# Last layer of a graph network: loop term through diagonals, interleaved norms, loop weights gathered last

### What does this kernel compute?

```python
alpha = leaky_relu(a_src[row2] + a_dst[col2] + a_edge)      # edges, then one loop per node
attn  = exp(alpha - max_of_target) / sum_of_target
agg   = segment_sum(attn[:, :, None] * xp[row2], col2)      # xp = x @ W, 3 heads
y     = (agg + gat_bias) @ lin_W + lin_b
h     = layernorm(x + y) * ln_g + ln_b                      # inside the layer
out   = layernorm(x + h)                                    # of the stack
```

### What does the change do?

The loop weights are no longer gathered after 157 groups: all 208 groups are gathered first, then the weights of two pairs, and those of the others one pair at a time in the node part. ScalarE spreads each pair's loop weights over diagonals; TensorE multiplies the rows of x by them, which gives x transposed and scaled per head, and VectorE adds that to the sums before the fused weights are applied once. The transposes, the copy of x transposed, the loop product with the fused weights, the bias product and the loop term's six VectorE operations go away. GpSimd makes x plus the bias row and x plus the norm's shift row. On VectorE the second norm of a pair and the first norm of the next are interleaved. Stores of the output move from GpSimd to SyncE, behind the loads. Some semaphores are merged.

```diff
+        def pairs3(eng, body):
+
+            for q in range(2):
+                body(q, q // 2, q % 2)
+            with eng.Fori(1, NP // 2 - 1) as u:
+                for s in range(2):
+                    body(2 * u + s, u, s)
+            for q in range(NP - 3, NP):
+                body(q, q // 2, q % 2)
+
+        def behind(q, n):
+            return isinstance(q, int) and q + n >= NP
...
-        ps_l = [[ps[1 + 2 * s + k][0:TN, 0:HEADS * P] for k in range(TP)] for s in range(2)]
+        ps_l = [ps_all[:, 1 + 2 * s:1 + 2 * s + TP, 0:HEADS * TN].rearrange("p k (h n) -> p k h n", h=HEADS) for s in range(2)]
...
+            def load_x3(q, u, s):
+                sp.dma_start(xb[:, s:s + 1, :, :], tiles_of(t3_d, q)).then_inc(pair_landed[s], 16)
+
+            for q in range(2):
+                load_x3(q, 0, q)
             sp.wait_ge(psum_free, FREED(C3 + 1))
             missing_groups(x_attention, x_attention)
-            load_rows(d3, t3_d)
+
+            def in_and_out(q, u, s):
+                if not behind(q, 2):
+                    sp.wait_ge(loops_scaled, q + 1)
+                    sp.wait_ge(x_shifted, 2 * q + 2)
+                    load_x3(q + 2, u + 1, s)
+                sp.wait_ge(d3.done, q + 1)
+                sp.dma_start(tiles_of(out, q), yb[:, s:s + 1, :, 0:P]).then_inc(out_stored[s], 16)
+            pairs3(sp, in_and_out)
+            for s in range(2):
+                sp.wait_ge(out_stored[s], 16 * ((NP + 1 - s) // 2))
...
-            def loop_weights():
-
-                pool.wait_ge(scan_out, 32)
-                for j in range(NT):
...
+                for j in range(TP * q, TP * (q + 1)):
                     pool.indirect_dma_start(
                         out=wloop[:, j, :], out_offset=None, in_=wl_d,
                         in_offset=bass.IndirectOffsetOnAxis(ap=end_i[:, j:j + 1], axis=0),
-                        bounds_check=EP - 1, oob_is_err=False).then_inc(wl_in, 16)
+                        bounds_check=EP - 1, oob_is_err=False).then_inc(wl_in[q % 2], 16)
...
                     gather_chunk(i, c, src_i[:, CH * g + c:CH * g + c + 1], t3_d, rows_landed[i])
-                if g == LOOPS_AT:
-                    loop_weights()
-
             missing_groups(t3_d)
 
-            def store_out(q, u, s, first):
-                pool.wait_ge(d3.done, q + 1)
-                pool.dma_start(tiles_of(out, q), yb[:, s:s + 1, :, 0:P]).then_inc(pair_stored[s], 16)
-            pairs(pool, store_out)
-            stored(d3)
+            def shifted(q, s):
+                pool.wait_ge(*d3.landed(s, q // 2))
+                if q >= 2:
+                    pool.wait_ge(d3.step, steps3(q - 2) + 5)
+                pool.tensor_tensor(zb[:, s, :, :], xb[:, s, :, :], lin_rows.unsqueeze(1).to_broadcast([TN, TP, P]),
+                                   ALU.add).then_inc(x_shifted, 1)
+                pool.tensor_tensor(bx[:, s, :, :], xb[:, s, :, :], ln_gb[:, 1, :].unsqueeze(1).to_broadcast([TN, TP, P]),
+                                   ALU.add).then_inc(x_shifted, 1)
+
+            pool.wait_ge(scan_out, 32)
+            pool.wait_ge(prep_dve, 10)
+            for q in range(2):
+                loop_weights(q)
+            pool.wait_ge(psum_free, FREED(C3 + 1))
+            for q in range(NP):
+                shifted(q, q % 2)
+                if q + 2 < NP:
+                    pool.wait_ge(diag_ready, q + 1)
+                    loop_weights(q + 2)
...
-            act.wait_ge(psum_free, FREED(C3 + 1))
-
-            def deviations3(q, s):
-                n = STEPS3 * q + 1 + TP * HEADS
-                deviations(d3, s, n + 4)
-                deviations(d3, s, n + 6 + 3 + 4)
-
-            def operands3(q, u, s, first):
-                act.wait_ge(d3.T, q + 1)
-                if not first:
-                    act.wait_ge(d3.Y, q - 1)
-                act.activation(xT[:, s, :], ps_t[s], ACT.Copy).then_inc(d3.xT, 1)
-                act.activation(aT[:, s, :, :], wide[:, :, bass.ds(PN * q, PN)], ACT.Copy).then_inc(d3.a, 1)
-                if not (first and s == 0):
-                    deviations3(q - 1, 1 - s)
-            pairs(act, operands3)
-            deviations3(NP - 1, 0)
+            def diagonal(q, u, s):
+                act.wait_ge(wl_in[s], 16 * TP * (u + 1))
+                if not (isinstance(q, int) and q < 2):
+                    act.wait_ge(loops_scaled, q - 1)
+                for k in range(TP):
+                    for h in range(HEADS):
+                        op = act.activation(diag[:, s, k, h, :], ident[0:TN, 0:TN], ACT.Copy,
+                                            scale=wloop_f[:, bass.ds(HEADS * (TP * q + k) + h, 1)])
+                op.then_inc(diag_ready, 1)
+
+            def deviations3(steps, s):
+                act.wait_ge(d3.step, steps)
+                act.activation(rstd[:, s, :], mv[:, s, :, 1], ACT.Sqrt, bias=norm_eps[0:TN, :]).then_inc(root, 1)
+
+            for q in range(3):
+                diagonal(q, q // 2, q % 2)
+            deviations3(AHEAD3, 0)
+
+            def norms3(q, u, s):
+                n = steps3(q)
+                if not behind(q, 3):
+                    diagonal(q + 3, u + 1 + s, 1 - s)
+                deviations3(n + 9, s)
+                if not behind(q, 1):
+                    deviations3(n + 14, 1 - s)
+            pairs3(act, norms3)
...
-            def layer3(q, u, s, first):
-                transpose_rows(d3, q, u, s)
-                pe.wait_ge(d3.xT, q + 1)
-                pe.wait_ge(d3.a, q + 1)
-                if not first:
-                    pe.wait_ge(d3.step, STEPS3 * (q - 2) + 1 + TP * HEADS)
+            def loops(q, u, s):
+                pe.wait_ge(*d3.landed(s, u))
+                pe.wait_ge(diag_ready, q + 1)
+                if not (isinstance(q, int) and q < 2):
+                    pe.wait_ge(operand_ready, q - 1)
                 for k in range(TP):
-                    pe.matmul(ps_l[s][k], xT[:, s, TN * k:TN * (k + 1)], fused3[:, :, :].rearrange("p h f -> p (h f)"),
-                              start=True, stop=True)
+                    mm = pe.matmul(ps_l[s][:, k, :, :].rearrange("p h n -> p (h n)"), xb[:, s, k, :],
+                                   diag[:, s, k, :, :].rearrange("p h n -> p (h n)"), start=True, stop=True)
+                mm.then_inc(loops_scaled, 1)
+
+            for q in range(2):
+                loops(q, 0, q)
+
+            def layer3(q, u, s):
+                pe.wait_ge(operand_ready, q + 1)
+                if not (isinstance(q, int) and q < 2):
+                    pe.wait_ge(x_summed3, q - 1)
+                for k in range(TP):
                     for h in range(HEADS):
-                        pe.matmul(ps_y[s][:, k, :], aT[:, s, h, TN * k:TN * (k + 1)], fused3[:, h, :], start=(h == 0), stop=False)
-                    mm = pe.matmul(ps_y[s][:, k, :], ones[0:1, 0:TN], row2[:, 3, :], start=False, stop=True)
+                        mm = pe.matmul(ps_y[s][:, k, :], aT[:, s, h, TN * k:TN * (k + 1)], fused3[:, h, :],
+                                       start=(h == 0), stop=(h == HEADS - 1))
                 mm.then_inc(d3.Y, 1)
-            pairs(pe, layer3)
+                if not behind(q, 2):
+                    loops(q + 2, u + 1, s)
+            pairs3(pe, layer3)
...
-            v.wait_ge(wl_in, 16 * NT)
-
-            def layer3(q, u, s, first):
-                n = STEPS3 * q
+
+            def operand3(q, s):
+                v.wait_ge(loops_scaled, q + 1)
+                if not (isinstance(q, int) and q < 2):
+                    v.wait_ge(d3.Y, q - 1)
+                v.tensor_tensor(aT[:, s, :, :].rearrange("p h (k n) -> p k h n", k=TP),
+                                wide[:, :, bass.ds(PN * q, PN)].rearrange("p h (k n) -> p k h n", k=TP),
+                                ps_l[s], ALU.add).then_inc(operand_ready, 1)
+
+            def statistics3(s, r):
+                for k in range(TP):
+                    v.bn_stats(st[:, s, k, :], r[:, s, k, :]).then_inc(d3.step, 1)
+
+            def moments3(s):
+                v.reg_add(norms, norms, 1)
+                for k in range(TP):
+                    v.bn_aggr(mv[:, s, k, :], st[:, s, k, :]).then_inc(d3.step, 1)
+
+            def residual3(q, s):
                 v.wait_ge(d3.Y, q + 1)
-                v.tensor_tensor(rb[:, s, :, :], ps_y[s], xb[:, s, :, :], ALU.add).then_inc(d3.step, 1)
-                for h in range(HEADS):
-                    v.wait_ge(d3.step, n + 1 + TP * h)
-                    for k in range(TP):
-                        v.scalar_tensor_tensor(rb[:, s, k, :], ps_l[s][k][:, h * P:(h + 1) * P],
-                                               wloop_f[:, bass.ds(HEADS * (TP * q + k) + h, 1)], rb[:, s, k, :],
-                                               ALU.mult, ALU.add).then_inc(d3.step, 1)
-                n = n + 1 + TP * HEADS
+                v.wait_ge(x_shifted, 2 * q + 1)
+                if not (isinstance(q, int) and q < 2):
```

(103 more changed lines are left out.)

### Where does the old version spend its time?

The page is one execution under the profiler, slowest core; times in us unless marked ns, Lnnn a source line. Parts: engine busy times, 40 slices in busy tenths (PEclk is TensorE's granted clock), DMA queues, the critical chain, the costliest instruction groups (busy, mean ns, idle before and its releaser), DMA issues. The chain is left out here.

```text
span 5043.8 us, 75846 instructions
## 1 busy us (share of the span) xinstructions
PE 2999.1 (59%) x21098; PEld 2287.7 (45%) x21099; DVE 2116.8 (42%) x6152; ACT 690.0 (14%) x1407; POOL 1494.2 (30%) x1601
## 2 busy tenths in 40 slices
PE   5888887879983699869942000000056416029976
PEld 3555555747762577547731000000055406029844
DVE  6777776232246322132233200000089883015566
ACT  2555554420013000110000000000000000000011
POOL 2333332110001000210035777777700027740011
PEclk9888888879996899889965555555578755555555
DMA  5555665129951898259931433333345415436400
GB/s 160 198 196 198 203 204 175 43 83 301 301 180 46 275 302 272 69 173 301 301 91 30 129 110 98 98 94 99 89 81 97 82 40 142 117 102 153 126 25 24
DMA packets 692433, 732.19 MB, mean 145 GB/s; under 512 B 285944, under 2 KB 519407, under 8 KB 685059
## 3 DMA queue, kind: packets, MB, share of 16 engines
q1 hardware_dynamic: 396266, 457.49, 28.4%
q10 hardware_dynamic: 246289, 199.50, 14.1%
q0 software_dynamic: 49824, 74.59, 6.4%
HBM read 551.05 MB, written 180.68 MB: 145 GB/s over the span
## 5 line engine op out<-in xcount | busy, mean ns | idle before, releaser
L1280 PE MATMUL ps<-slices,wide 128*128 128x304 f16 x7644 | 994.7, 294 | 51.7 <-DVE wide L1764 51.7
L768 POOL DMA_INDIRECT rows<-x_rows,src_i x832 | 860.7, 1034 | 264.1 <-issue 256.3
L1280 PEld LDWEIGHTS ps<-slices,wide 128*128 128x128 f16 x7644 | 750.5, 98 | 295.7 <-issue 43.4
L1479 PE MATMUL ps<-slices 128*128 128x75 bf16 x4992 | 282.8, 218 | 901.7 <-issue 762.8
L1479 PEld LDWEIGHTS ps<-slices 128*128 128x128 bf16 x4992 | 239.7, 111 | 944.9 <-issue 815.1
L1780 DVE SCALAR_TENSOR_TENSOR wide<-ps,scale,wide 128x19 f32 x1248 | 296.4, 237 | 697.5 <-PE ps L1280 526.2
L1219 PE MATMUL ps<-weighted,slices 128*128 128x57 f32 x1664 | 364.4, 418 | 327.9 <-DVE weighted L1627 111.4
L1219 PEld LDWEIGHTS ps<-weighted,slices 128*128 128x128 f32 x1664 | 357.9, 332 | 334.3 <-issue 220.9
L2052 DVE TENSOR_TENSOR hT<-ps,hT 128x600 f32<-128x600 f32 x104 | 76.5, 773 | 811.9 <-remote 639.3
L1667 DVE TENSOR_TENSOR wide<-wide,ps 128x38 f32 (+1 forms) x832 | 168.4, 202 | 374.8 <-remote 164.8
L1195 PE MATMUL ps<-hT,slices 128*128 128x475 f16 (+1 forms) x832 | 227.6, 421 | 129.9 <-DVE hT L1619 129.9
(11 more groups left out here) (284 smaller groups left out, 3599.7 us busy)
## 6 DMA issues: line engine op xcount, KB each, us to landing
slices<-adjacency SPq DMA_DIRECT2D x546, 532.0 KB, 4.9
x_of_edges<-rows SPq DMA_DIRECT2D x208, 256.0 KB
slices<-x_of_edges ACTq DMA_DIRECT2D x208, 256.0 KB
rows<-in_edge_attr SPq DMA_DIRECT2D x207, 256.0 KB
adjacency<-wide ACTq DMA_DIRECT2D x26, 1862.0 KB, 7.1
adjacency<-slices ACTq DMA_DIRECT2D x26, 1862.0 KB, 7.2
slices<-src_low ACTq DMA_DIRECT2D x52, 512.0 KB
rows<-x_rows,src_i POOLq DMA_INDIRECT x832
```

Source lines behind the costliest of these rows:

```text
L768: pool.indirect_dma_start(out=packed[i][:, c, :], out_offset=None, in_=table, in_offset=bass.IndirectOffsetOnAxis(ap=rows_of, axis=0)).the ...
L1280: mm = pe.matmul(ps_d[b], high_low[:, part, QS * s + q, :], slices[:, s, :, AW * q:AW * (q + 1)], start=(s == 0 and q == 0 and part == 0), ...
L1479: mm = pe.matmul(ps_g[b][:, c, 0:HEADS * QH], edges[:, k, :], tab_b[:, n, k, :, :].rearrange("p h i -> p (h i)"), start=(k == 0 and n == 0 ...
```

### How long did it take before?

| | |
|---|---|
| time, median of 3 runs | 5050.14 us (5047.35 to 5050.38) |
| profiled execution: time, span | 5045.35 us, 5043.8 us |
| row gathers, line 768, whole program | 832, 860.7 us busy |
| loop weights, line 864 | 50, 81.0 us busy, 502.3 us idle before them |
| sums of the last layer, line 1219, in the chain | 4149.78 to 4771.39 us |
| VectorE, node part, mean: add of 250 rows in PSUM and x, line 2185 | 424 ns |
| statistics, line 1793; moments, line 1797 (two of each a norm) | 285 ns; 165 ns |
| reciprocal, line 1799; subtract and scale, line 1802 (two a norm) | 166 ns; 343 ns |

### What happened to the run time?

Run time went up by 0.78%.

The changed kernel takes 5088.19 us in the median of 9 runs (5077.44 to 5093.91), the kernel before 5048.74 us in the median of 10 beside it: ratio 1.0078, 95% interval 1.0067 to 1.0089, about 39 us slower. The profiled execution took 5093.03 us, its span is 5091.4 us.

A forecast was written before the change was run, and what follows sets the result against it. Two stages were taken to decide: the row gathers holding back scores and sums, and the node part with its new ring through SyncE. From 5050 us, + 10 + 26 = 5086 us, range 5040 to 5130.

The forecast's parts named there:

- Moving the last 204 gathers gains nothing: Score stage and sums: scores start about 260 us later, sums shrink from 622 to 363 us, net +10 us.
- a rest of 10 us: Score stage and sums: net cost counted because beside gathers the scores advance a little less than the sums did, +10 us.
- The gathers are what holds: Score stage: GpSimd's row gathers hold back what runs beside them, 36 matmuls per 100 us against 683 per 50 us after.
- The ring of one pair: Node part: SyncE's load waits for an earlier pair to be done, closing a new ring, 12.2 us a turn.
- a share of 0.8: Node part, one turn of the ring: about 0.8 us estimated for issue and semaphores.
- The node part as a whole: Node part, 25 pairs: first pair some 17 us, 22 turns 268, last two and store 13: 298 us, +26.
- The way to the other side: Node part: ring has slack, VectorE sets the pace, 165 us, kernel 4953 us; faster by over 0.2% had chance 0.22.

### Why was the prediction right?

The main cause, why the change did not make the kernel faster, is a ring in the node part, through SyncE. The change lets SyncE load the rows of a pair only behind the store of the pair three before, and VectorE needs the products of that load inside the pair that follows the stored one. So load, loop products, next pair's sums, residual, norm, done, store follow one another once for every pair, 11.98 us; in the kernel before, the corresponding turn took 21.3 us for two pairs. The node part grew from 272 to 290 us although it has less work. With the load issued ahead of that store, and nothing else changed, one turn covers two pairs again: a pair took 5.94 us, the node part 158 us, and the kernel 0.9805 of the time before instead of 1.0078. Of the 39 us lost the node part has 18; about 20 us more is the new order of the gathers.

Point by point:

- **Moving the last 204 gathers gains nothing.** I argued that row gathers hold back whatever TensorE does beside them, so that taking them out of the sums only puts them in front of the scores: 260 us on, 259 off, a rest of 10 us because the scores would advance less beside them than the sums did. The sums did shrink to 366 us (363 forecast). The gathers, however, took 284 us in their new place, about 1.39 us each with the gaps (the stretch of gathers grew from 864 to 1148 us), not the 1.28 us that they took beside the sums. The scores did advance meanwhile: from the start of the last gather beside them to the first sum it took 497 us, against 505 us before. From the first gather to the last sum the traces show 20 us for the order; with one wait put back alone, by which GpSimd pauses after 157 groups until the loop weights are known, the kernel took 1.0047 of the time before instead of 1.0078, about 16 us, with 7 to 24 us in the interval. The mechanism stood. The term was too small, and its reason was not the right one: the gathers are dearer beside the scores.
- **The gathers are what holds.** With the stores of the gathered rows moved behind all gathers, TensorE still issued 36 matmuls per 100 us until the gathers ended. The prediction had read this from the order of events alone.
- **The ring of one pair.** Forecast 12.2 us a turn, measured 11.98. Its terms were further off than its sum: the load took 3.3 to 4.1 us plus 0.6 to 0.9 us from the store's issue to the load's, where I had 3.39 us and a share of 0.8; the loop products 2.84 us, not 3.28; the sums alternate between 1.5 and 2.5 us, not 2.56 each time. Part of the good agreement of the sum is luck.
- **The node part as a whole.** Forecast 298 us (+26), measured 290 in the trace (+18); by the ratio with that wait put back, about 24 us remain beside the order. In the traces one term is 10 us too small and the other 8 us too large, so that the total (5086 us forecast, 5088.19 measured) agrees better than its parts, which is luck too.
- **The way to the other side.** I gave 165 us for the node part if the ring had slack and VectorE's work of about 6.5 us a pair set the pace. With one turn for two pairs it took 158 us, so the price was near, but not for that reason: VectorE was busy for 113 of the 158 us, and the chain went on through the ring, now 11.88 us for two pairs, and through the gathers of the loop weights.

The load's time to land has one more side. The Trainium skill, "DMA: Bandwidth & Descriptors", section "Queues, rings and completion order", states that SyncE's queue has one ring on each DMA engine and that descriptors are consumed there in ring order. From that I infer that a load issued behind a store lands later; the page does not say by how much. The traces agree as far as they go: loads behind a store landed in 3.32 to 4.10 us in the steady turns, loads before the change, when GpSimd issued the stores, in 2.93 to 3.47 us. No run tells the ring's order from the two transfers merely being under way together.

So the expected gain went two ways. VectorE's 40 us and TensorE's 70 us of saved work in the node part turned into waits for the load (158 us of TensorE's idle time). The 256 us taken off the sums were spent again before them, and about 20 us more.

### What carries over to other kernels?

When a loop is software-pipelined, follow each in-order queue around the loop and count how many iterations one turn covers: a load issued behind a store that waits for "done" closes a ring, and if its product is needed before the next "done" the ring covers a single iteration and its latency is the pace. Issue loads ahead of such stores in the same queue, which gives the ring one iteration more; here that place in the order was worth 2.7% of the whole program. Before moving work that stalls its neighbours, look at what runs in the new place: the stall moves with it.

### What did the hardware show that was not expected?

Beside the row gathers TensorE does not run the score stage slowly, it issues one instruction per gather. In order of time, after the change:

```profile
3540.70 1.10 POOL L807 DMA_INDIRECT rows<-x_rows,src_i  x1 [0.30 <-issue]
3541.80 0.22 PE L1539 MATMUL ps<-slices 128*128 128x75 bf16 x1 [2.58 <-issue]
3542.10 1.10 POOL L807 DMA_INDIRECT rows<-x_rows,src_i  x1 [0.31 <-issue]
3543.20 0.10 PEld L1539 LDWEIGHTS ps<-slices 128*128 128x128 bf16 x1 [2.69 <-issue]
3543.50 1.09 POOL L807 DMA_INDIRECT rows<-x_rows,src_i  x1 [0.30 <-issue]
```

A weight load in one gap, its matmul in the next: 36 and 36 for 73 gathers in 100 us, while the profile shows nothing that TensorE waits for. In the sums of the kernel before the count is near to this, 16 TensorE instructions for a group and a group every 22.4 us, about 18 gathers, but the picture is another: the instructions of a group run in one burst of 2 us, and TensorE and VectorE then both stand idle for about 20 us beside the gathers.

```profile
4315.23 1.84 PE L1219 MATMUL ps<-weighted,slices 128*128 128x57 f32 x8 [20.63 <-DVE weighted L1627]
4337.43 1.95 PE L1219 MATMUL ps<-weighted,slices 128*128 128x57 f32 x8 [20.36 <-issue]
```

So one instruction per gather is shown for the score stage alone; whether one cause holds both stages back is not shown. The row gathers too take longer in the score stage, 1.10 us each in the first rows above, against 0.94 us for most of those beside the sums. The pace outlasts the gathers: in the kernel before the last one ended at 3645.8 us and TensorE ran freely from 3672.4 us on. The gathers of the loop weights, also indirect and no shorter, do not hold it: in the kernel before TensorE issued 229 matmuls in the 50 us from 4150 us, beside 33 of them (columns as in the stretches above).

```profile
4150.00:4200.00 50.00, 49.28 (x229) 48.77 (x229) 26.52 (x113) 0.00 (x0) 39.96 (x33) 0.50 0.66 147
```

The two kinds differ in the bytes of a row, 512 against 12, among other things; which difference counts, and by what the instructions are held, was not tried and stays open.
